# A fused two-layer gated cross-attention kernel: moving ScalarE's weight loads behind the context, the butterfly coefficients ahead of the first stores, and a semaphore of its own for two bias columns

## The chip, the core and the metric

The kernel runs on one NeuronCore of a Trainium2 chip. The metric is device time in microseconds. Before the change the median of three runs is 1378.38 us (1375.13 to 1380.36).

## The reference

Sixteen sequences `x` of 256 tokens by 256 features pass through four residual blocks. `ctx_1024` holds 77 context tokens per sequence.

```python
x = x + tanh(g_xattn[0]) * xattn0(layernorm(x), ctx, ...)  # 16 heads of 16, mask
x = x + tanh(g_ffn[0])   * ffn0(layernorm(x), ...)         # fp4 quantise, gate/up/down, 704 hidden
x = x + tanh(g_xattn[1]) * xattn1(layernorm(x), ctx, ...)  # layernorm of ctx, 16 heads of 64, rope, lengths
x = x + tanh(g_ffn[1])   * ffn1(layernorm(x), ...)         # W_exp, butterfly, gelu, butterfly, W_con
```

A butterfly is a product of ten sparse 1024 by 1024 stages, each with 512 blocks of 2 by 2 coefficients. `ffn1` adds the bias `b_exp` after `W_exp`, applies the up butterfly, adds `up_bias`, takes gelu, applies the down butterfly and multiplies by `W_con`.

## The kernel before, in words

The work has two parts. In a prologue, written out by hand, the weights are brought to the form that the loop needs. In the main part the sixteen sequences pass through stages a (the first two blocks) and b (the last two), staggered so that one sequence's b runs beside the next one's a. Each engine follows its own written list: BEGIN_PE, BEGIN_ACT, BEGIN_DVE, BEGIN_POOL and BEGIN_SP for the prologue and the first sequences, then ORDER_... for the loop. An engine runs its list strictly in order, and semaphores tie the lists together.

TensorE's list begins `kT k0 v0 uT bc a_T kN g k1_0 v1_0 a_q v1_1 dC a_s0`. These are:

- kT: the 1232 context rows (`ctx_n`, ten tiles) are transposed in five turns. Each turn waits for its block of the context (`ld_ctx[n]`).
- k0: eight turns multiply the transposed context by `wk0`. ScalarE evacuates each turn in two instructions (line 671) into one of three slots of `k0_ring`, and SyncE stores the slot in DRAM (line 447). From turn 3 on ScalarE waits, before it evacuates, for the store that last used the slot.
- v0: five turns multiply the context by `wv0`. ScalarE evacuates them into `v0_out`, and SyncE's `v0o` stores all five at once (lines 454 and 455).
- uT: `W_exp` is transposed into `wexpT`, four turns.
- bc: eight turns of 8-row and 16-row matmuls spread the butterfly coefficients, staged on 8 or 16 partitions, over 128 partitions. They wait for all twenty coefficient DMAs (`ld_stage`). VectorE's `bf_build` needs their result.
- a_T, kN: the transposes of the first sequence and of the normalised context. After them come g (a weight's transposes), k1 and v1 (the second block's keys and values), and uA, which multiplies `wexpT` with its bias column.

The turns go round four banks of PSUM. Turn u may start once turn u-4 is evacuated:

```python
if u >= 4:
    pe.wait_ge(pre_ev, u - 3)
```

ScalarE's list begins `loads kT k0 v0 uT bc kN a_T g`. Its `loads` issues six DMAs: two for `w_gate`, one for `W_exp`, two with 4-byte pieces for the bias columns `b_exp` and `up_b`, and one for `w_down` (lines 633 to 638). All evacuations stand behind them.

SyncE's list begins `loads k0_0 k0_1 k0_2 k0_3 a_x k0_4 loads2 v0o k0_5 k0_6 k0_7 loads3 a_k v1_0 k1_0`. Its `loads` issues 24 DMAs (lines 397 to 419): the identity, the first sequence, the context, `wk0` and `wv0`, small constants, `wq0` and `wo0`, the norm's vectors, the rotary table, a bias and the gates. `loads2` issues the twenty coefficient DMAs (lines 424, 427 and 429; 8 KB each) and then the second block's key and value weights (line 432). `loads3` brings `W_con` and biases (lines 436 to 441). `a_k` loads the first sequence's keys, after all eight k0 stores (line 518).

Of the kernel before, what the change touches and what calls it, by code (L numbers as in the profile page):

```python
# [6 lines left out]
P = 128  # L7
# [8 lines left out]
B, S, D = 16, 256, 256  # L16
# [141 lines left out]
def flamingo_kernel(nc, x, ctxt, lens, mask, g_xattn, g_ffn, w_q0, w_k0, w_v0, w_o0, w_gate, w_up, w_down,  # L158
# [4 lines left out]
    with es:  # L163
        def sb(name, shape, dt=F32):
            return es.enter_context(nc.sbuf_tensor(name, list(shape), dt))
# [4 lines left out]
        def sem(name):  # L170
            return es.enter_context(nc.semaphore(name))
# [32 lines left out]
        upb = sb("upb", [P, MF])  # L204
# [21 lines left out]
        def area(at, shape):  # L226
            n = math.prod(shape)
            letters = "abcd"[:len(shape)]
            return AR[:, at:at + n].rearrange(f"p ({' '.join(letters)}) -> p {' '.join(letters)}", **dict(zip(letters, shape)))
# [13 lines left out]
        wexpT = area(10072, (MF, D + 1))  # L243
# [82 lines left out]
        ld_g, ld_u, ld_d, ld_w1, ld_wq1, ld_stage, ld_wcon, ld_wexp = (  # L326
            sem(n) for n in ("ld_g", "ld_u", "ld_d", "ld_w1", "ld_wq1", "ld_stage", "ld_wcon", "ld_wexp"))
        dn_out, dn_in, up_out, up_in, row_out, row_in = (sem(n) for n in ("dn_out", "dn_in", "up_out", "up_in", "row_out", "row_in"))
        ld_ctx = [sem(f"ld_ctx{n}") for n in range(5)]
        xa_in, y_out = sem("xa_in"), sem("y_out")  # L330
        kv_var, kv_rstd, kv_n, kv_len, len_out, v0_done = (sem(n) for n in ("kv_var", "kv_rstd", "kv_n", "kv_len", "len_out", "v0_done"))
        k0_done, k1_done, v1_done = ([sem(f"{n}_done{r}") for r in range(3)] for n in ("k0", "k1", "v1"))
        k1_ps, k1_ready, bvo_ps, bvo_ev = (sem(n) for n in ("k1_ps", "k1_ready", "bvo_ps", "bvo_ev"))
# [28 lines left out]
        def schedule(eng, begin, order, step, prepare):  # L362

            order = [(n, int(o)) for n, o in (entry.split(":") for entry in order.split())]
            assert sorted(n for n, _ in order) == sorted(step)
            last = 3
            words = [(n, int(k or 0)) for n, _, k in (word.partition("@") for word in begin.split())]
            first = [(n, k) for n, k in words if n not in prepare]  # L370
            assert {n for n, _ in first} <= set(step) and set(prepare) <= {n for n, _ in words}
            offset = dict(order)
            assert all(k < last - offset[n] for n, k in first)
            for n, k in words:
                if n in prepare:
                    prepare[n]()
                else:
                    step[n](k)

            def written_out(i):  # L380
                for n, o in order:
                    if 0 <= i - o < B and (n, i - o) not in first:
                        step[n](i - o)

            for i in range(last):
                written_out(i)
            with eng.Fori(last, B) as i:
                for n, o in order:
                    step[n](i - o if o else i)
            for i in range(B, B + last):  # L390
                written_out(i)
# [3 lines left out]
        def _(sp):  # L395
            def loads():
# [20 lines left out]
                sp.dma_start(bk1[:, :, :], b_k1.rearrange("(g p e) -> p g e", p=P, e=2)).then_inc(ld_kn, 16)  # L417
                for n, gsrc in enumerate((g_xattn, g_ffn)):
                    sp.dma_start(gates[:, 2 * n:2 * n + 2], gsrc.partition_broadcast(P)).then_inc(ld_gate, 16)

            def loads2():
                for u, w in enumerate((up_w, dn_w)):
                    for t in range(4):
                        sp.dma_start(stage_lo[:, (4 * u + t) * 256:(4 * u + t + 1) * 256].rearrange("p (k r) -> p k r", r=4),
                                     w[3 + t].rearrange("(k l) a b -> l k (a b)", l=8)).then_inc(ld_stage, 16)
                    for t in range(3):
                        sp.dma_start(stage_hi[:, (3 * u + t) * 128:(3 * u + t + 1) * 128].rearrange("p (m r) -> p m r", m=MF),
                                     w[t].rearrange("(m h l) a b -> h m (l a b)", h=16, l=4)).then_inc(ld_stage, 16)
                        sp.dma_start(stage_top[:, (3 * u + t) * 128:(3 * u + t + 1) * 128].rearrange("p (k r) -> p k r", r=4),
                                     w[LO + t].rearrange("(k l) a b -> l k (a b)", l=16)).then_inc(ld_stage, 16)  # L430
                for dst, src in ((wk1, w_k1), (wv1, w_v1)):
                    sp.dma_start(dst[:, :, :], src.rearrange("(c p) n -> p c n", p=P)).then_inc(ld_kv1, 16)

# [130 lines left out]
            def done():  # L564
                sp.wait_ge(y_out, 16 * B + 16)

            schedule(sp, BEGIN_SP, ORDER_SP, {"a_x": a_x, "a_k": a_k, "a_v": a_v, "b_k": b_k, "b_v": b_v, "b_y": b_y},
                     {"loads": loads, "loads2": loads2, "loads3": loads3, "v0o": v0o, "lno": lno, "dn": dn, "up": up, "w1q": w1q, "row": row,
                      **{f"k0_{n}": k0(n) for n in range(8)}, **{f"k1_{n}": k1(n) for n in range(16)},
                      **{f"v1_{n}": v1o(n) for n in range(NT)}})  # L570
# [59 lines left out]
        @block.scalar  # L630
        def _(act):
            def loads():
                act.dma_start(raw_g[:, 0:IC - 1, :], w_gate[0:(IC - 1) * P].rearrange("(m p) n -> p m n", p=P)).then_inc(ld_g, 16)
                act.dma_start(raw_g[0:IR, IC - 1, :], w_gate[(IC - 1) * P:I0]).then_inc(ld_g, 16)
                act.dma_start(wexp[:, :, :], w_exp.rearrange("(c p) n -> p c n", p=P)).then_inc(ld_wexp, 16)
                act.dma_start(wexpT[:, :, D:D + 1], b_exp.rearrange("(m p o) -> p m o", p=P, o=1), allow_slow_non_contiguous=True).then_inc(ld_wexp, 16)
                act.dma_start(upb[:, :], up_b.rearrange("(m p) -> p m", p=P), allow_slow_non_contiguous=True).then_inc(ld_wexp, 16)
                act.dma_start(raw_d[:, :, :], w_down.rearrange("(c p) n -> p c n", p=P)).then_inc(ld_d, 16)

            def load_u():  # L640
# [8 lines left out]
            def copy(dst, src, s):  # L649
                nc.scalar.activation(dst, src, ACT.Copy).then_inc(s, 1)  # L650

            def turn(u):
                act.wait_ge(pre_ps, u + 1)
                return Sc[u % 4]

            def halves(bank):
                return bank[:, :].rearrange("p (m n) -> p m n", m=2)
# [48 lines left out]
                    copy(bfw[:, 2048 + 384 * n:2432 + 384 * n], turn(E["bc"] + 4 + n)[:, 0:384], pre_ev)  # L706

            def up_T():
                act.wait_ge(ld_wexp, 16 * 3)
                for n in range(4):  # L710
                    copy(wexpT[:, 2 * n:2 * n + 2, 0:D], halves(turn(E["uT"] + n)), pre_ev)

# [126 lines left out]
            def b_e(n):  # L839
                def piece(j):  # L840
                    act.wait_ge(b.e_ps, 4 * j + n + 1)
                    for m in (2 * n, 2 * n + 1):
# [11 lines left out]
                           **{f"a_gu{n}": a_gu(n) for n in range(4)}, **{f"a_hT{t}": a_hT(t) for t in range(T)},  # L854
                           **{f"b_e{n}": b_e(n) for n in range(4)}},
                     {"loads": loads, "load_u": load_u, "gates": gates_tanh, "kT": kT, "k0": k0, "v0": v0p, "kN": kN, "bc": bf_bc, "uT": up_T,
                      "g": fp4_T(wg_T, "g"), "u": fp4_T(wu_T, "u"), "d": fp4_dT, "dC": dn_C, "uA": up_A, "uB": up_B, "dB": dn_B,
                      "dA": dn_A, "uC": up_C, "bexp_ready": bexp_ready, **{f"v1_{n}": v1p(n) for n in range(NT)}})
# [3 lines left out]
        def _(pe):  # L862
            def mm(out_, lhsT, rhs, start, stop):
                return nc.tensor.matmul(out_, lhsT, rhs, start=start, stop=stop, skip_group_check=True)  # L864

            def tr(out_, in_, rows=P):
                return nc.tensor.transpose(out_, in_, ident[0:rows, 0:rows])  # L867

            def turn(u):
                if u >= 4:  # L870
                    pe.wait_ge(pre_ev, u - 3)
                if u == E["scores"]:
                    pe.wait_ge(a.sub, T)
                if u == E["scores1"]:
                    pe.wait_ge(a.sub, 2 * T)
                return Sc[u % 4]
# [86 lines left out]

            def up_T():
                pe.wait_ge(ld_id, 16)
                pe.wait_ge(ld_wexp, 16 * 3)
                for n in range(4):
                    bank = turn(E["uT"] + n)
                    for m in (2 * n, 2 * n + 1):
                        for c in range(C):  # L970
                            last = tr(bank[:, (m % 2) * D + c * P:(m % 2) * D + (c + 1) * P], wexp[:, c, m * P:(m + 1) * P])
                    last.then_inc(pre_ps, 1)
# [31 lines left out]

            def up_A():
                pe.wait_ge(bf_dense, 2)
                pe.wait_ge(pre_ev, E["uT"] + 4)
                for m in range(MF):
                    mm(turn(E["uA"] + m)[:, 0:D + 1], dense["A0"][:, m, :], wexpT[:, m, :], True, True).then_inc(pre_ps, 1)
# [789 lines left out]
```

## Time and profile before

| what | value |
|---|---|
| median of three runs | 1378.38 us |
| profiled execution | 1380.16 us |
| its span, first to last instruction | 1378.4 us |
| TensorE busy | 1291.0 us, 94% |
| VectorE busy | 1049.6 us, 76% |
| ScalarE busy | 495.4 us, 36% |
| GpSimd busy | 325.9 us, 24% |
| mean granted TensorE clock | 0.978 |
| moved by DMA | 52.93 MB, mean 38 GB/s |

Times in rows are in microseconds from the start of the span. PE is TensorE's matmuls, PEld its weight loads, DVE VectorE, ACT ScalarE, POOL GpSimd, SP SyncE. A q behind an engine's name marks instructions of its queue, such as DMA issues, which count as no busy time. PEclk is the granted TensorE clock: 1.00 is 2.4 GHz and 0.50 is 1.2 GHz. One matmul of the program in float32 shows as two instructions.

### The profile page before, as it was taken

To read this page: it belongs to the slowest core of one execution; us is meant where nothing else is said; L and a number is where in the kernel's file an instruction comes from. 1 tells how busy PE (TensorE), PEld (TensorE's weight loads), DVE (VectorE), ACT (ScalarE), POOL (GpSimd) and SP (SyncE) were. 2 spreads that over 40 slices of the span, in tenths; PEclk is the share of its full clock that TensorE was granted. 3 is DMA by queue.
4 is the path that set the end of the run, shared out by engine and by line. 5 is a ranking of instruction groups with operands and counts; after the bars stand their busy time and mean duration, and the time that the engine had idled before them with its cause. 6 is when DMAs were issued, how large, how long until landed. Compare 5 with 4: busy or idle time off the path is not lost.

```text
span 1378.4 us, 24120 instructions
## 1 busy us (share of the span) xinstructions
PE 1291.0 (94%) x8852; PEld 975.3 (71%) x8852; DVE 1049.6 (76%) x2022; ACT 495.4 (36%) x900; POOL 325.9 (24%) x297
## 2 busy tenths in 40 slices
PE   6788997999999999999999999999999999999887
PEld 5464675677777777777868677777777777777665
DVE  5587886878787878788887878787888887878531
ACT  4342231333343434334343434343434343343231
POOL 0010003141413223232322221314131322322120
PEclk9799998999999999999999999999999999999989
DMA  9827431101010101010010101010101010100000
GB/s 209 183 71 186 121 122 41 22 0 43 1 41 1 31 10 30 11 30 11 8 33 0 41 0 41 0 41 0 41 0 40 1 30 11 30 11 17 10 9 8
DMA packets 95572, 52.93 MB, mean 38 GB/s; under 512 B 66321, under 2 KB 90177, under 8 KB 95282
## 3 DMA queue, kind: packets, MB, share of 16 engines
q1 hardware_dynamic: 91442, 49.26, 14.8%
q10 hardware_dynamic: 4096, 3.22, 0.8%
q8 instruction: 21, 0.34, 0.1%
q14 instruction: 13, 0.11, 0.0%
HBM read 32.28 MB, written 20.18 MB: 38 GB/s over the span
## 4 chain that ended last, share of the span: by engine, by line
PE 70%; DVE 12%; issue 5%; DMA 5%; ACT 4%; SPq 2%; POOL 1%; DVEq 0%; ACTq 0%; POOLq 0%
PE psB L864 41%; PE psA L864 21%; PE psB L867 6%; DVE sm L1532 3%; DMA xa<-in_x 3%; ACT AR L650 2%; DVE AR L1523 2%; DVE nm L1521 2%; ACT AR L775 1%; PE psA L867 1%; DVE XB L1538 1%; DMA scr_v<-v 1%; POOL AR L615 1%; DMA xb<-in_L_xattn_W_v 1%; DMA scr_v<-xb 1%
## 5 line engine op out<-in xcount | busy, mean ns | idle before, releaser
L615 POOL TENSOR_TENSOR AR<-AR,rl 128x1232 f32<-128x1232 f32 x64 | 143.3, 2249 | 621.7 <-DVE rl L1534 621.7
L650 ACT ACTIVATE AR<-psB 77x512 f32<-77x512 f32 (+2 forms) x256 | 135.0, 565 | 189.4 <-PE psB L867 152.0
L867 PE MATMUL psB<-ident,AR 128*77 128x128 f32 (+2 forms) x1024 | 152.0, 285 | 22.9 <-ACT AR L650 14.2
L867 PEld LDWEIGHTS psB<-ident,AR 128*77 128x77 f32 (+2 forms) x1024 | 112.1, 145 | 74.3 <-ACT AR L650 34.7
L864 PE MATMUL psB<-wo,AR 128*128 128x256 f32 x640 | 149.1, 384 | 1.7
L864 PEld LDWEIGHTS psB<-wo,AR 128*128 128x128 f32 x640 | 117.9, 190 | 22.7 <-ACT AR L650 5.1
L775 ACT ACTIVATE AR<-AR 128x1232 f32<-128x1232 f32 x64 | 78.8, 1231 | 150.7 <-DVE AR L1523 150.7
L864 PE MATMUL psB<-AR,wexp 128*128 128x256 f32 x512 | 121.0, 386 | 0.7 <-ACT AR L650 0.7
L864 PE MATMUL psB<-wcon,AR 128*128 128x256 f32 x512 | 117.3, 382 | 0.9 <-ACT AR L843 0.9
L1521 DVE TENSOR_REDUCE nm<-psA 128x16 f32<-128x1232 f32 x64 | 91.1, 1423 | 31.0 <-PE psA L864 31.0
L864 PE MATMUL psA<-xT_b,wq 128*128 128x256 f32 x512 | 113.1, 379 | 0.0
L1662 DVE SCALAR_TENSOR_TENSOR AR<-psA,bq,rope 128x256 f32<-128x256 f32 x256 | 104.7, 475 | 6.5 <-PE psA L864 5.7
L864 PEld LDWEIGHTS psB<-AR,wexp 128*128 128x128 f32 x512 | 97.2, 195 | 15.9 <-ACT AR L650 1.1
L864 PEld LDWEIGHTS psB<-wcon,AR 128*128 128x128 f32 x512 | 95.9, 190 | 17.2 <-ACT AR L843 1.3
L864 PEld LDWEIGHTS psA<-xT_b,wq 128*128 128x128 f32 x512 | 100.3, 196 | 10.3 <-issue 0.2
L809 ACT ACTIVATE AR<-psB 128x352 f32<-128x352 f32 x64 | 29.7, 464 | 197.3 <-PE psB L864 197.3
L1532 DVE TENSOR_REDUCE sm<-AR 128x16 f32<-128x1232 f32 x64 | 91.5, 1430 | 6.2 <-ACT AR L775 6.0
L864 PE MATMUL psB<-wd_T,AR 128*128 128x256 f32 (+1 forms) x384 | 94.3, 387 | 0.0
L1523 DVE TENSOR_TENSOR AR<-psA,nm 128x1232 f32<-128x1232 f32 x64 | 92.2, 1441 | 2.2
L864 PE MATMUL psB<-wg_T,xT_a 128*128 128x352 f32 x256 | 89.3, 472 | 1.4 <-DVE AR L1607 0.7
L864 PE MATMUL psB<-wu_T,xT_a 128*128 128x352 f32 x256 | 87.2, 464 | 0.0
L864 PEld LDWEIGHTS psB<-wd_T,AR 128*128 128x128 f32 (+1 forms) x384 | 70.2, 189 | 19.0 <-issue 10.6
(163 smaller groups left out, 1984.6 us busy)
## 6 DMA issues: line engine op xcount, KB each, us to landing
scr_k<-AR SPq DMA_DIRECT2D x24, 308.0 KB, 3.0
v<-scr_v SPq DMA_DIRECT2D x16, 308.0 KB
kr<-scr_k SPq DMA_DIRECT2D x16, 308.0 KB, 3.6
xa<-in_x SPq DMA_DIRECT2D x16, 256.0 KB, 3.0
out<-XB SPq DMA_DIRECT2D x16, 256.0 KB, 2.2
scr_v<-v SPq DMA_DIRECT2D x12, 256.0 KB, 3.5
kp<-scr_k SPq DMA_DIRECT2D x16, 154.0 KB, 2.9
scr_v<-xb SPq DMA_DIRECT2D x6, 256.0 KB, 3.0
```

The costliest lines, as they stand in the source:

```text
L615: nc.gpsimd.tensor_tensor(p_[t], p_[t], bc(rl[:, t, :].rearrange("p (r h) -> p r h", r=4), 3, K), ALU.mult).then_inc(s.pn, 1)
L650: nc.scalar.activation(dst, src, ACT.Copy).then_inc(s, 1)
L775: nc.scalar.activation(p_(t), p_(t), ACT.Exp).then_inc(s.p, 1)
L809: nc.scalar.activation(th[:, n % 2, :], A0[:, 0:HB], ACT.Tanh, scale=0.5).then_inc(a.th, 1)
L864: return nc.tensor.matmul(out_, lhsT, rhs, start=start, stop=stop, skip_group_check=True)
L867: return nc.tensor.transpose(out_, in_, ident[0:rows, 0:rows])
L1521: st.did(V.tensor_reduce(out=m4, axis=AX_X, op=ALU.max, negate=True, in_=scores4))
L1523: V.tensor_tensor(p_[t], scores4, bc(m4, 3, K), ALU.add).then_inc(s.sub, 1)
L1532: st.did(V.tensor_reduce(out=sm[:, t, :].rearrange("p (r h) -> p r h", r=4), in_=p_[t], axis=AX_X, op=ALU.add))
L1538: V.scalar_tensor_tensor(out=dst, in0=bank[:, 0:D], scalar=tg[:, gate:gate + 1], in1=src, op0=ALU.mult, op1=ALU.add).then_inc(done, 1)
L1662: last = V.scalar_tensor_tensor(out=rt[:, g % 2, f], in0=Sc[g][:, e * S:(e + 1) * S], scalar=bq1[:, g, e:e + 1], in1=rope[:, r, :], op0=AL ...
```

## The change

ScalarE's `loads` first waits until the fourth block of the context has landed. The two bias DMAs signal on a new semaphore, `ld_bias`, so that the transposes of `W_exp` wait only for `W_exp`, and `up_A`, which reads the bias column, waits for the biases. ScalarE's own wait for the three DMAs goes. The twenty coefficient DMAs move from `loads2` to the end of SyncE's `loads`, which puts them ahead of the stores k0_0 to k0_4.

```diff
-        xa_in, y_out = sem("xa_in"), sem("y_out")
+        xa_in, y_out, ld_bias = sem("xa_in"), sem("y_out"), sem("ld_bias")
...
                 for n, gsrc in enumerate((g_xattn, g_ffn)):
                     sp.dma_start(gates[:, 2 * n:2 * n + 2], gsrc.partition_broadcast(P)).then_inc(ld_gate, 16)
-
-            def loads2():
                 for u, w in enumerate((up_w, dn_w)):
                     for t in range(4):
                         sp.dma_start(stage_lo[...], w[3 + t]...).then_inc(ld_stage, 16)
                     for t in range(3):
                         sp.dma_start(stage_hi[...], w[t]...).then_inc(ld_stage, 16)
                         sp.dma_start(stage_top[...], w[LO + t]...).then_inc(ld_stage, 16)
+
+            def loads2():
                 for dst, src in ((wk1, w_k1), (wv1, w_v1)):
...
             def loads():
+                act.wait_ge(ld_ctx[3], 16)
                 act.dma_start(raw_g[:, 0:IC - 1, :], ...).then_inc(ld_g, 16)
...
-                act.dma_start(wexpT[:, :, D:D + 1], b_exp...).then_inc(ld_wexp, 16)
-                act.dma_start(upb[:, :], up_b...).then_inc(ld_wexp, 16)
+                act.dma_start(wexpT[:, :, D:D + 1], b_exp...).then_inc(ld_bias, 16)
+                act.dma_start(upb[:, :], up_b...).then_inc(ld_bias, 16)
...
             def up_T():
-                act.wait_ge(ld_wexp, 16 * 3)
...
                 pe.wait_ge(ld_id, 16)
-                pe.wait_ge(ld_wexp, 16 * 3)
+                pe.wait_ge(ld_wexp, 16)
...
             def up_A():
                 pe.wait_ge(bf_dense, 2)
+                pe.wait_ge(ld_bias, 32)
```

## Rows read from the trace of the kernel before

**Rows 1.** Chain of waits in order of time, to 60 us: start, duration, what.

```profile
15.42 17.39 PE psA L864 x72
...
34.56 7.33 issue
41.89 12.28 PE psA L864 x16
54.17 1.05 PE psB L867 x4
```

**Rows 2.** Timeline, SyncE's queue: start, duration, engine, line, out<-in, count.

```profile
15.86 0.99 SPq L419 DMA_DIRECT2D gates<-in_g_ffn  x1
...
18.71 5.54 SPq L447 DMA_DIRECT2D scr_k<-AR  x5
...
24.30 2.46 SPq L424 DMA_DIRECT2D AR<-in_L_ffn_up_weights  x4
...
37.18 0.43 SPq L429 DMA_DIRECT2D AR<-in_L_ffn_down_weights  x1
...
38.18 0.61 SPq L429 DMA_DIRECT2D AR<-in_L_ffn_down_weights  x1
```

**Rows 3.** Windows: stretch, length, busy PE PEld DVE ACT POOL; PEclk, DMA share, GB/s.

```profile
20.00:22.00 2.00, 2.00 (x9) 1.45 (x8) 2.00 (x8) 0.62 (x2) 0.00 (x0) 1.00 1.11 365
36.00:38.00 2.00, 0.00 (x0) 0.00 (x0) 2.00 (x8) 0.00 (x0) 0.00 (x0) 0.88 0.54 15
...
46.00:48.00 2.00, 2.00 (x4) 0.67 (x3) 0.00 (x0) 0.87 (x2) 0.00 (x0) 0.50 1.02 371
...
57.00:58.00 1.00, 1.00 (x7) 1.00 (x6) 1.00 (x5) 1.00 (x4) 0.00 (x0) 0.50 1.15 132
58.00:60.00 2.00, 1.62 (x14) 1.26 (x13) 1.93 (x13) 2.00 (x6) 0.00 (x0) 1.00 1.20 117
...
128.00:130.00 2.00, 2.00 (x5) 1.01 (x4) 1.12 (x3) 0.00 (x0) 0.00 (x0) 0.58 0.18 16
```

**Rows 4.** Timeline, ScalarE: the same columns, in brackets the idle time before.

```profile
4.04 6.74 ACTq L638 DMA_DIRECT2D wd_T<-in_L_ffn_w_down  x1
...
21.70 0.93 ACT L671 ACTIVATE AR<-psA,head 128x308 f32<-128x308 f32 x2 [1.38 <-DMA scr_k<-AR]
...
56.16 4.17 ACT L688 ACTIVATE AR<-psA,lnb,lng 128x256 f32<-128x256 f32 x9 [1.47 <-PE psA L867]
```

**Rows 5.** DMA issues in 0 to 24 us: KB each, us from issue to landing.

```profile
scr_k<-AR SPq DMA_DIRECT2D x5, 308.0 KB, 2.9
AR<-in_ctx SPq DMA_DIRECT2D x4, 256.0 KB, 8.7
...
gates<-in_g_ffn SPq DMA_DIRECT2D x1, 1.0 KB, 5.5
...
ident<-c_ident SPq DMA_DIRECT2D x1, 64.0 KB, 2.3
```

**Rows 6.** DMA issues in 24 to 45 us.

```profile
scr_k<-AR SPq DMA_DIRECT2D x3, 308.0 KB, 7.8
```

**Rows 7.** Timeline, TensorE's matmuls of k0, v0 and uT.

```profile
15.42 8.62 PE L864 MATMUL psA<-AR,x 128*128 128x308 f32 x32 [1.21 <-DMA xb<-in_L_xattn_W_v]
...
23.91 8.90 PE L864 MATMUL psA<-xb,AR 128*128 128x256 f32 x40
...
32.65 1.91 PE L867 MATMUL psA<-ident,wexp 128*128 128x128 f32 x16
```

**Rows 8.** Timeline: TensorE goes on after a later wait.

```profile
123.60 0.77 PE L867 MATMUL psA<-ident,wexp 128*128 128x128 f32 x2 [4.40 <-ACT v L650]
```

**Rows 9.** Timeline: later issues of SyncE, and the first scores on TensorE.

```profile
39.88 0.47 SPq L454 DMA_DIRECT2D scr_v<-AR  x1
...
59.42 1.24 SPq L518 DMA_DIRECT2D kp<-scr_k  x1
...
76.55 0.69 PE L864 MATMUL psA<-maskneg,identb 128*128 128x308 bf16 x4 [0.89 <-ACT wcon L650]
```

More of the change, by code:

```diff
@@ L635, in loads @@
                 act.dma_start(wexp[:, :, :], w_exp.rearrange("(c p) n -> p c n", p=P)).then_inc(ld_wexp, 16)
-                act.dma_start(wexpT[:, :, D:D + 1], b_exp.rearrange("(m p o) -> p m o", p=P, o=1), allow_slow_non_contiguous=True).then_inc(ld_wexp, 16)
-                act.dma_start(upb[:, :], up_b.rearrange("(m p) -> p m", p=P), allow_slow_non_contiguous=True).then_inc(ld_wexp, 16)
+                act.dma_start(wexpT[:, :, D:D + 1], b_exp.rearrange("(m p o) -> p m o", p=P, o=1), allow_slow_non_contiguous=True).then_inc(ld_bias, 16)
+                act.dma_start(upb[:, :], up_b.rearrange("(m p) -> p m", p=P), allow_slow_non_contiguous=True).then_inc(ld_bias, 16)
                 act.dma_start(raw_d[:, :, :], w_down.rearrange("(c p) n -> p c n", p=P)).then_inc(ld_d, 16)
```

## The prediction

> **What bounds the kernel now.** I read the page first: TensorE is busy for 94% of the span. Nothing in the loop is touched, so the change can only move the moment at which the loop's work begins. The chain of waits in order of time shows where the start is lost [rows 1]. The reader is to see one unbroken stretch of TensorE work from 15.42 to 34.56 us (k0, v0, uT), then 7.33 us in which it waits for nothing that the profile names, and then bc for 12.28 us. The wait is for the coefficients. The timeline of SyncE's queue shows their twenty issues from 24.30 to 38.79 us, behind the first stores [rows 2], and bc starts 3.1 us after the last one. Last I read windows. The clock falls during the wait (0.88 over 36 to 38 us) and stays at 1.2 GHz through all of bc [rows 3]. From bc's end on TensorE has only short waits until the loop, so I carry a shift of bc's end to the end of the kernel one for one. If a later wait absorbs part of it, the result is smaller than the sum in either direction.
>
> **What goes.** With the coefficients first in SyncE's order the 7.33 us wait before bc disappears. The half clock in bc can go too: bc's 12.28 us at 1.2 GHz would be 6.14 us at 2.4 GHz, a second gain of up to 6.1 us.
>
> **What comes: the stores of k0 are late.** SyncE issues in order. Today its 24 loads end at 16.85 us (15.86 + 0.99) and the first k0 store is issued at 18.71 [rows 2]. Now twenty DMAs stand between. ScalarE has three slots, so the evacuation of turn k0_3 needs the landing of store k0_0. Even today each later turn waits for its slot, 1.38 us in the row shown [rows 4]. Turns k0_7 and v0_0 on TensorE need the evacuations of k0_3 and k0_4. TensorE therefore stops after k0_6, and all of v0, uT and bc stand behind it.
>
> When does store k0_0 land? From the first coefficient issue to the start of bc is 41.89 - 24.30 = 17.6 us. Beginning at 16.85 this ends at 34.4. Two things come on top. The queues still hold other loads at that time: the gates' DMA, issued at 15.86, needs 5.5 us to land where the identity on an empty queue needs 2.3, a backlog of up to 3.2 us [rows 5], and the DMA share at 20 to 22 us is 1.11 with 365 GB/s [rows 3]. Between nothing and 3.2 us I take 2, because the k0 stores that share this stretch today are gone from it. The store's own 308 KB at some 350 GB/s are 0.9 us. That gives 37.3 us. The ends are these. If SyncE issues it at 16.85 + 14.49 = 31.3 and it lands after the 2.9 us of the early stores [rows 5], it is there at 34.2. With the full backlog it is 38.5. I lean to the late side because the coefficient transfers look bound by their many 16-byte pieces and not by the issues: at 36 to 38 us the DMA share is 0.54 at 15 GB/s [rows 3], and stores issued behind bulk loads took 7.8 us [rows 6].
>
 The 7.8 us against 2.9 us agrees with it.
>
> **The sum.** The durations are from [rows 4] for the evacuation and [rows 7] for TensorE.
> - store k0_0 lands: 37.3
> - evacuation of k0_3, two instructions, 0.93: 38.2
> - k0_7, four of the thirty-two instructions, 4 x 8.62 / 32 = 1.08: 39.3
> - v0, 8.90, and uT, 1.91: 50.1
> - extra time at half clock: TensorE has waited again, so the clock is down when it resumes. Today it rises at 58.0, 3.9 us after the transposes begin at 54.17 [rows 1, 3]. After the wait that ends at 123.60 it rises at about 129.7, since 128 to 130 shows 0.58 [rows 3, 8], which is 6.1 us. Half of 3.9 to 6.1 us is 1.9 to 3.1; I take 2.5: 52.6
> - bc at full clock, 6.14: 58.8
>
> Today bc ends at 41.89 + 12.28 = 54.17. The end of bc comes 4.6 us later. A little comes back: the a_T transposes (1.05 us at half clock) and the first turn of kN now run at full clock before ScalarE's kN evacuation at 56.16 [rows 1, 4], worth about 0.9 us. Net: 3.7 us slower. The profiled execution has a span of 1378.4 and its own time is 1380.16, 1.8 us above the median of the runs shown. Put on the median, 1378.4 + 3.7 gives 1382 us.
>
> **Edits counted at nothing.** The wait in ScalarE's `loads`. Behind it stand six DMA issues, and behind these all evacuations. Today the six end at 10.78 us, the last one alone holding the queue for 6.74 us [rows 4], so they take up to 10.8 us from the start of the span. SyncE's 24 issues in 16.85 us are 0.7 us apart, the fourth context block, its sixth, is issued by about 4.2 us, and lands 2.3 to 8.7 us later [rows 5], at 6.5 to 12.9. ScalarE is then free at 17 to 24 us, and k0 begins 4.6 us later as it does today (15.42 - 10.78), at 22 to 28, against 15.42. Seven turns of 1.08 us end at 29 to 36 us. That is before the 38.2 us at which k0_3's slot is served. So the 6 to 13 us that ScalarE loses at the start are hidden by the late store. If that cover went, they would be the next bound. The context landing sooner is hidden in the same way. The split of the semaphores saves nothing either: uT follows v0 without a gap today [rows 1], and `up_A` comes even later. VectorE gets its constants sooner, but `bf_build` waits for bc.
>
> SyncE's later items: `v0o` waits for the last v0 evacuation, today issued at 39.88, then at about 52.0, 12 us later. If all behind it shifts alike, the keys' load moves from 59.42 to 71.5 and lands some 3 us after; the first scores move from 76.55 to 80 [rows 9]. That leaves some 5 us, so I count nothing.
>
> **Rivals.**
> 1. *bc stays at 1.2 GHz* (this is the slower side). In bc the matmuls have 8 or 16 rows. Today the clock does not rise in 12.28 us of them although the window 46 to 48 is busy to the full, while the 128-row transposes raise it in 3.9 us [rows 3]. If they also let it fall, bc pays up to 6.1 us more, and the 0.9 us are not won: 4.6 + 6.1 = 10.7, so 1389 us; with the fall halfway 1386. Against it: v0 and uT bring 10 us of dense work ahead of bc, and it needs some time to fall. It decides from the moment the clock falls within bc. The Trainium skill (TensorE: Matmul & The Clock Gate, section "Part 1: The HAM clock gate") has the clock follow how busy the array was lately. If any matmul counts as busy, bc would keep the full clock and the forecast stands; the row at 46 to 48 us, all busy at 0.50, speaks against so simple a reading.
> 2. *The coefficients go out fast.* With ScalarE silent at first, the twenty could be bound by issue alone: the cheapest took 0.43 us, with the gap 0.47 [rows 2], so 9.4 us in all. Issued by 26.3, the store lands at 29.2, 8.1 us before my value, and the change gains 4.4 us. If the short wait also leaves the clock up, another 2.5: 6.9, so 1371.5 to 1374. The 0.54 share at 15 GB/s and the first four's 2.46 us speak against it.
> 3. *The lateness is absorbed.* ScalarE's and SyncE's stores set a wait of 4.40 us before 123.60 [rows 8]. If that wait is set by something that the shift does not move, the loss shrinks to nothing: 1378.4. Against it: its stores wait on TensorE's own results.
>
> **Chances.** The forecast 0.50 (its own range 1379 to 1384, from landings at 34.2 and 38.5 and the two half-clock ends), rival 1 0.28, rival 2 0.10, rival 3 0.12. What a measurement can tell from no change is about 0.5%, or 6.9 us: below 1371.5 or above 1385.3. Faster comes only from the best of rival 2: 0.06. Slower comes from rival 1 and from the forecast with a later landing than 38.5 us: 0.33. Same: 0.61. The range that should hold 8 in 10 is 1374 to 1390.
>
> **What would show it.** Each step has its place in the profile of the changed kernel. SyncE's queue should show the twenty issues from about 17 to 31 us, and the first scr_k store right behind them. ScalarE's line 671 should show an idle time of 8 us or more before its fourth pair, released by the store. TensorE should stop between about 30 and 38 us, start v0 at half clock, run from there through uT into bc without a gap, and end bc near 58.8. The clock windows over bc decide rival 1. The prediction is wrong if TensorE's stop comes elsewhere (in kT, behind ScalarE's issues), if store k0_0 lands before 33 us, or if the first scores wait for the keys.

## The result, and the profile after

The changed kernel takes 1387.6 us (median of 12 runs, 1381.52 to 1391.31) against 1380.32 us for the kernel before (12 runs, 1375.04 to 1385.38). The ratio is 1.0056, 95% interval 1.0034 to 1.0078. That is 7.7 us slower, 4.7 to 10.8; the two medians differ by 7.3. A later set of runs on another occasion gave 1385.52 us and a ratio of 1.0051 (1.0031 to 1.0071). The forecast was 1382 us with a range of 1374 to 1390: the direction and this range held, but the loss was twice the forecast of 3.7 us, outside the forecast's own range of 1379 to 1384, and just over the 6.9 us from which the prediction called a result slower (its chance for that was 0.33).

The profiled execution of the changed kernel took 1381.52 us, the shortest of its twelve, with a span of 1379.7 us. The page:

```profile
PE 1287.6 (93%) x8852; PEld 976.5 (71%) x8852; DVE 1049.6 (76%) x2022; ACT 495.8 (36%) x900; POOL 325.9 (24%) x297
...
PEclk8799998999999999999999999999999999999899
```

TensorE's busy time is as before within 0.3%, and the first digit of the clock is 8 where it was 9.

The timeline of the changed kernel's prologue, all engines (start, duration, engine, line, operation, in brackets the idle time before and what ended it):

```profile
10.96 6.30 ACTq L639 DMA_DIRECT2D wd_T<-in_L_ffn_w_down  x1
...
14.73 8.45 SPq L422 DMA_DIRECT2D AR<-in_L_ffn_up_weights  x4
...
19.99 8.53 PE L864 MATMUL psA<-AR,x 128*128 128x308 f32 x28
...
29.98 1.90 SPq L427 DMA_DIRECT2D AR<-in_L_ffn_down_weights  x1
...
32.92 4.92 SPq L447 DMA_DIRECT2D scr_k<-AR  x5
...
35.40 0.93 ACT L672 ACTIVATE AR<-psA,head 128x308 f32<-128x308 f32 x2 [10.07 <-DMA scr_k<-AR]
...
36.47 2.39 PE L864 MATMUL psA<-AR,x 128*128 128x308 f32 x4 [7.96 <-ACT AR L672]
...
38.65 10.76 PE L864 MATMUL psA<-xb,AR 128*128 128x256 f32 x40
...
49.25 1.91 PE L867 MATMUL psA<-ident,wexp 128*128 128x128 f32 x16
...
51.09 7.24 PE L864 MATMUL psA<-AR 8*128 8x512 f32 x16
...
60.32 4.59 ACT L689 ACTIVATE AR<-psA,lnb,lng 128x256 f32<-128x256 f32 x10 [1.47 <-PE psA L867]
...
64.26 1.24 SPq L518 DMA_DIRECT2D kp<-scr_k  x1
...
80.71 0.69 PE L864 MATMUL psA<-maskneg,identb 128*128 128x308 bf16 x4 [0.89 <-ACT wcon L651]
```

The rows answer to [rows 2, 4, 7 and 9]. SyncE begins the coefficients at 14.73 us and issues the first k0 store at 32.92, where it did so at 18.71 before. ScalarE, which has nothing to evacuate into, sits idle for 10.07 us before the fourth k0 turn. TensorE stops for 7.96 us and goes on with k0_7 at 36.47. From there it runs through v0, uT and bc without a gap. The wait of 7.33 us ahead of bc [rows 1] is gone, and bc takes 7.24 us where it took 12.28. It ends at 58.33. The first scores follow bc's end by 22.38 us, as before (80.71 and 58.33; 76.55 and 54.17 [rows 9]). Here are the windows of the same execution (stretch, length, busy PE, PEld, DVE, ACT and POOL, then PEclk, DMA share and GB/s):

```profile
12.00:14.00 2.00, 0.00 (x0) 0.00 (x0) 1.82 (x9) 0.00 (x0) 0.00 (x0) 0.50 1.10 357
...
38.00:40.00 2.00, 2.00 (x6) 1.41 (x5) 0.00 (x0) 1.39 (x4) 0.00 (x0) 0.50 0.86 222
44.00:46.00 2.00, 2.00 (x11) 1.75 (x10) 0.00 (x0) 0.60 (x2) 0.00 (x0) 1.00 0.73 297
54.00:56.00 2.00, 2.00 (x7) 1.01 (x6) 0.00 (x0) 1.65 (x3) 0.00 (x0) 1.00 1.03 327
56.00:58.00 2.00, 2.00 (x5) 0.72 (x3) 0.00 (x0) 0.98 (x2) 0.00 (x0) 0.57 1.03 326
58.00:60.00 2.00, 2.00 (x9) 1.75 (x9) 1.08 (x9) 0.49 (x1) 0.00 (x0) 0.50 1.12 161
```

The clock is at 1.2 GHz from 12 us, while TensorE waits for ScalarE, and at 38 to 40 us once more, behind the stop. It is back at 2.4 GHz at 44 us. It falls inside bc, between 56 and 58, though TensorE is busy for the whole of that window.

### The profile page after: what moved, and what is told of

The parts are those of the page before. It is cut to its first block, busy times and chain, and to the rows that moved or that the text cites. A ratio compares the mean times of both kernels' runs of the same rounds, so it can differ in the third digit from the quotient of the medians.

```text
span 1379.7 us, 24119 instructions
## 1 busy us (share of the span) xinstructions
PE 1287.6 (93%) x8852; PEld 976.5 (71%) x8852; DVE 1049.6 (76%) x2022; ACT 495.8 (36%) x900; POOL 325.9 (24%) x297
## 4 chain that ended last, share of the span: by engine, by line
PE 69%; DVE 12%; DMA 5%; issue 5%; SPq 5%; ACT 4%; POOL 1%; DVEq 0%; ACTq 0%; POOLq 0%
PE psB L864 41%; PE psA L864 20%; PE psB L867 6%; DVE sm L1533 3%; DMA xa<-in_x 3%; ACT AR L651 2%; DVE AR L1524 2%; DVE nm L1522 2%; ACT AR L775 1%; DVE XB L1539 1%; PE psA L867 1%; DMA scr_v<-v 1%; POOL AR L615 1%; SPq L422 1%; DMA scr_v<-xb 1%
```

## The experiments

**Why 7 us and not 4: more executions of both kernels.** The first comparison of traces gave 4.2 us (58.33 against 54.17 at bc's end), which is not what was timed. So both programs were profiled again.

again_before (no edit):

> The kernel before once more. My theory: bc takes 12.28 us again, since the 7 us wait ahead of it always brings the clock down, and its end lies within 1 us of 54.2; the spread of this kernel comes from its last 80 us alone. Rival: its bc varies as well, 8 to 12 us, and then the profile at hand overstates what the change could win there.

1378.97 us, ratio 1.0005 (0.9985 to 1.0026). Its bc starts at 38.22 and not at 41.89, so my theory that its end repeats within 1 us fell. The timeline of this execution, k0 on TensorE, SyncE's coefficient issues and bc:

```profile
15.11 10.89 PE L864 MATMUL psA<-AR,x 128*128 128x308 f32 x32 [0.90 <-DMA xb<-in_L_xattn_W_v]
...
24.30 2.35 SPq L424 DMA_DIRECT2D AR<-in_L_ffn_up_weights  x4
...
29.79 2.89 SPq L424 DMA_DIRECT2D AR<-in_L_ffn_down_weights  x4
...
35.20 1.34 SPq L429 DMA_DIRECT2D AR<-in_L_ffn_down_weights  x1
...
38.22 10.19 PE L864 MATMUL psA<-AR 8*128 8x512 f32 x16 [1.83 <-issue]
```

again_after (no edit):

> The changed kernel once more, for the spread between executions of one program. My theory: what the instructions wait for repeats (TensorE stops before k0_7 until 36 us, bc follows uT without a gap), but the moment at which the clock falls within bc does not, so bc takes anything from 6.2 to 12.3 us (7.24 in the profile at hand), and the time above the profiled 1381.5 us lies in stretches at 1.2 GHz, in bc and at the end. Rival (a wait that the profile at hand does not have, for a late DMA for instance, is usual in this kernel): bc's end or the loop's start is later by several us with the same clock.

1385.52 us. The timeline of this execution, SyncE's stores of k0, then k0_7 and bc on TensorE:

```profile
30.93 6.76 SPq L447 DMA_DIRECT2D scr_k<-AR  x5
...
36.54 2.39 PE L864 MATMUL psA<-AR,x 128*128 128x308 f32 x4 [6.85 <-ACT AR L672]
...
50.83 7.57 PE L864 MATMUL psA<-AR 8*128 8x512 f32 x16
```

Here the wait's end repeats within 0.1 us, and bc takes 7.57 us. The theory held for the waits. That time above the fastest run lies in stretches at 1.2 GHz this profile can't show, as its execution (1380.98 us) is itself the fastest of the nine. Two more profiles of the kernel before and one of the changed kernel followed (no edits).

> The kernel before, a third profile. In the first, the four down coefficient DMAs of line 424 held SyncE's queue for 4.41 us and bc began at 41.89; in the second 2.89 us and 38.22. My theory now: the start of bc follows the last coefficient issue by some 2 to 3 us and lies nearer to 38.2 than to 41.9 in most executions, so the first profile was a late one and the loss of the change, taken against the usual bc end of 48 to 51 us, is 7 to 9 us and not 4. Rival: 41.9 is the usual start and 38.2 the exception; then two more looks show bc's end at 54 and the 7 us need another cause, later in the kernel.

Timeline of this execution, the four down coefficient DMAs and bc:

```profile
29.28 3.65 SPq L424 DMA_DIRECT2D AR<-in_L_ffn_down_weights  x4
...
39.74 12.28 PE L864 MATMUL psA<-AR 8*128 8x512 f32 x16 [3.90 <-issue]
```

> The kernel before, a fourth profile, for the same question: bc's start within 1 us of 38.2 and its end at 48 to 51 by my theory, 41.9 and 54.2 by the rival.

The same two rows of the timeline of this one:

```profile
29.34 2.79 SPq L424 DMA_DIRECT2D AR<-in_L_ffn_down_weights  x4
...
37.99 10.68 PE L864 MATMUL psA<-AR 8*128 8x512 f32 x16 [2.04 <-issue]
```

> The changed kernel, a third profile. TensorE's stop before k0_7 ended at 36.5 and bc at 58.3 and 58.4 in the first two. My theory: bc's end within 2 us of 58.3 again, since the first store goes out behind the same twenty DMAs in every execution. Rival: it varies as much as the kernel before, 53 to 60.

Timeline of this execution of the changed kernel, bc:

```profile
49.80 8.34 PE L864 MATMUL psA<-AR 8*128 8x512 f32 x16
```

The four executions of the kernel before end bc at 54.17, 48.41, 52.02 and 48.67 us, mean 50.8. The three of the changed kernel end it at 58.33, 58.40 and 58.14, mean 58.3. The difference is 7.5 us, and the timed loss is 7.7 and 7.0 us. It reaches the loop. As a mark of where the loop begins I take a wait of TensorE near 320 us that all the kernels have. It comes at 325.44, 318.89, 322.37 and 319.27 us in the kernel before, mean 321.5, and at 327.89, 328.78 and 328.86 in the changed one, mean 328.5. In the timelines of the fourth profile of the kernel before and of the changed kernel this mark reads:

```profile
319.27 1.12 PE L867 MATMUL psB<-ident,AR 128*77 128x128 f32 x8 [0.34 <-ACT AR L650]
```

```profile
327.89 1.12 PE L867 MATMUL psB<-ident,AR 128*77 128x128 f32 x8 [0.34 <-ACT AR L651]
```

The wait ahead of bc, 7.33 us in the profile that the prediction was read from, was 1.83, 3.90 and 2.04 us in the others. The reader is to see two things that vary in the kernel before. One is how long the coefficient DMAs hold SyncE's queue: the four down ones of line 424 hold it for 2.89, 3.65 and 2.79 us here and for 4.41 us in the profile that the prediction was read from, and the last of the twenty issues ends at 36.54, 37.28 and 36.23 us here and at 38.79 there. That profile had the latest bc of the four. The other is k0 on TensorE: 8.62 us there [rows 7], 10.89, 10.44 and 10.61 us here. So uT also ended 1.3 to 1.8 us later here, which shortens the wait but moves no work of bc. Why k0 differs is read only from its pace: here TensorE shows 5 to 7 instructions of k0 in each window of 2 us up to 20 us and 9 or 10 in the next ones, while the clock column reads 1.00 in all of them. The expectations for the last two held in their starts (39.74 is nearer to 38.2 than to 41.9, and 37.99 is within 1 us of 38.2), but the third ended bc at 52.02, outside the 48 to 51 us given. "Usual" is a spread of 4 us and not one value.

**The two edits apart.**

e1_scalar_wait_only, the changed kernel with the coefficients back behind store k0_4 (it keeps ScalarE's wait and the new bias semaphore):

```diff
+            def loads2():
                 for u, w in enumerate((up_w, dn_w)):
...
-            def loads2():
                 for dst, src in ((wk1, w_k1), (wv1, w_v1)):
```

> ScalarE's wait for the context and the bias semaphore stay, the coefficient DMAs go back behind store k0_4. My theory (the changed kernel loses by the coefficients ahead of the k0 stores; ScalarE's late start is hidden there): here nothing hides ScalarE's late start. k0 begins at about 20.0 us as in the changed kernel (15.42 before), the coefficients go out some 4.6 us later than in the kernel before, bc ends about 58.5 at the half clock (54.17 before), so about 4 us slower than before, for another reason than in the changed kernel. Rival (ScalarE's wait costs nothing anywhere, the context's earlier landing pays for it): bc ends at 54 and the time is that of before.

1383.56 us, ratio 1.0039 (1.0016 to 1.0063): slower, as the theory said. Its timeline, k0 and bc on TensorE and between them SyncE's first coefficient issues:

```profile
19.84 10.69 PE L864 MATMUL psA<-AR,x 128*128 128x308 f32 x32
...
29.16 2.83 SPq L424 DMA_DIRECT2D AR<-in_L_ffn_up_weights  x4
...
46.62 12.28 PE L864 MATMUL psA<-AR 8*128 8x512 f32 x16 [5.71 <-issue]
```

k0 starts at 19.84 us, and with it everything behind: the coefficient issues, which stand behind store k0_4, begin at 29.16 instead of 24.30, bc starts at 46.62 and ends at 58.90, at half clock. ScalarE's wait, with no more than the bias semaphore beside it, moves bc's end as far as the whole change does.

e2_coefs_only, the kernel before with only the coefficients moved (`loads2` begins at the key and value weights):

> Only the coefficient DMAs move ahead of the stores; ScalarE issues its loads at once as in the kernel before. My theory: TensorE starts k0 at 15.4 and then stops before k0_7 until store k0_0 has landed, at 35 to 38 us, since the loads are later by the sharing (they end at 16.9 instead of 14.7). bc ends at 58 to 61, 4 to 7 us slower than before, the loss of the changed kernel or 1 to 2 us more. Rival (ScalarE's late start is the loss): k0_7 comes without a long stop, bc ends by 54, same time as before or faster.

1386.39 us, ratio 1.0049 (1.0030 to 1.0067). Its timeline, SyncE's first coefficient issues, then k0_7 and bc on TensorE:

```profile
16.40 4.70 SPq L422 DMA_DIRECT2D AR<-in_L_ffn_up_weights  x4
...
34.30 2.39 PE L864 MATMUL psA<-AR,x 128*128 128x308 f32 x4 [8.98 <-ACT AR L671]
...
47.35 8.82 PE L864 MATMUL psA<-AR 8*128 8x512 f32 x16
```

TensorE stops for 8.98 us ahead of k0_7 and bc ends at 56.17. This is 2.0 us behind the first profile of before, less than the 4 to 7 us expected, and 5.4 us behind the mean of the four; the mark near 320 us comes at 328.51, 7.0 us behind. So each edit alone loses, by 0.39% and 0.49%, and both together by 0.51 to 0.56%. They don't add up: with the store late, a late k0 costs nothing more.

e6_bias_only, the bias semaphore alone:

> The kernel before with the bias columns on their own semaphore alone. Both theories expect nothing that can be told: uT follows v0 without a gap before, so bc still ends near 54.2 us and the time stays within 0.3% of before.

1380.98 us, ratio 1.0010 (0.9990 to 1.0031), bc from 38.20 to 50.48 us. Nothing that can be told in the time; bc's end was given near 54.2 and falls among the four of the kernel before instead.

**The suspected wait taken away.** Eight slots for the k0 turns, one each, so that no evacuation waits for a store. The slots lie where nothing else is written until later, and what is written there later waits for the stores.

```diff
-        k0_ring = area(5120, (3, 2, KB * K))
+        k0_ring = [area(16224 + 616 * n, (2, KB * K)) for n in range(4)] + [area(5120 + 616 * n, (2, KB * K)) for n in range(3)]
...
+        k0_ring.insert(4, XB[:, 0:616].rearrange("p (e n) -> p e n", e=2))
...
-                    if n >= 3:
-                        act.wait_ge(k0_done[n % 3], 16 * (n // 3))
```

e3_after_8slots, on the changed kernel:

> The changed kernel with a slot of its own for each of the eight k0 turns, so no evacuation waits for a store. My theory: TensorE runs k0, v0, uT and bc from 20.0 us without a stop: 8.6 + 8.9 + 1.9 + 6.1, with part of k0 at half clock about 1 us more, bc ends at 46 to 47 against 58.3 in the changed kernel: 12 us faster than it, 7 to 8 us faster than before. If something else than the store held the changed kernel, it stays near 1385 us.

1378.94 us, ratio to the kernel before 1.0011 (0.9993 to 1.0028). Its timeline, k0 and bc on TensorE:

```profile
20.49 10.28 PE L867 MATMUL psA<-AR,x 128*128 128x308 f32 x32
...
41.09 8.90 PE L867 MATMUL psA<-AR 8*128 8x512 f32 x16
```

The stop is gone: k0, v0, uT and bc run without a break and bc ends at 49.99, 8.3 us ahead of the changed kernel. That is less than the 12 expected, since k0 took 10.28 us and bc 8.90 us, and k0 began 0.5 us later. The clock falls in bc (0.64 over 44 to 46 us); k0 ran at half pace until about 24 us (5 instructions in 22 to 24 us, 9 in 24 to 26), though the clock column reads 1.00 in both windows. It removes the whole loss and wins nothing.

e4_coefs_8slots, the same eight slots with the coefficients moved and ScalarE's loads issued at once, as in the kernel before (the bias columns too share the old semaphore, for which e6 shows no difference that can be told):

> The kernel before with the coefficients ahead of the stores and eight slots, ScalarE's loads at once. With the store's cover gone, ScalarE's late start is what is left of the change: k0 from 15.4, uT ends at 34.6, the coefficients land at 35 to 37, bc ends at 42 to 43: 3 to 4 us faster than the variant with ScalarE's wait, 11 us faster than before (about 1369). Rival (ScalarE's wait pays for itself by the faster landing of the coefficients): the two variants are equal.

1370.94 us, ratio 0.9947 (0.9925 to 0.9968): 7.3 us faster than the kernel before and 8.0 us faster than e3. Its timeline, k0, bc and a later wait on TensorE:

```profile
14.83 8.56 PE L867 MATMUL psA<-AR,x 128*128 128x308 f32 x32 [0.87 <-DMA xb<-in_L_xattn_W_v]
...
33.70 7.85 PE L867 MATMUL psA<-AR 8*128 8x512 f32 x16
...
64.38 1.13 PE L867 MATMUL psA<-XB,AR 128*128 128x256 f32 x4 [2.18 <-ACT v L653]
```

k0 starts at 14.83 and bc ends at 41.55, 8.4 us ahead of e3. With its cover gone, ScalarE's wait costs 8 us in the timed medians, not the 3 to 4 expected. In these two executions it is 5.7 us by the start of k0, 1.7 us by a slower k0 and 1.05 us by bc.

e4_look2, the same kernel profiled once more:

> The variant with the coefficients first, eight slots and ScalarE's loads at once, a second profile. Its first showed TensorE waiting 2.18 us at 64.4 us for a late store, with 6.8 us at 1.2 GHz behind it, in an execution 6 us above its median. My theory: the wait is there in some executions only, bc's end stays at 41 to 44 us and the loop starts 6 to 10 us ahead of the kernel before. Rival: the wait is always there and the lead at the loop's start is 6.3 us as in the first.

Timeline of this execution, k0 and bc on TensorE:

```profile
15.00 10.51 PE L867 MATMUL psA<-AR,x 128*128 128x308 f32 x32 [0.78 <-DMA xb<-in_L_xattn_W_v]
...
35.82 8.76 PE L867 MATMUL psA<-AR 8*128 8x512 f32 x16
```

Here bc runs from 35.82 to 44.58, later than the 41 to 44 us given, and only 5.4 us ahead of e3: k0 took 10.51 us and bc 8.76, as in e3. So of the 8.4 us only the 5.5 us of k0's start repeat. The wait ahead of dC is 0.69 us where it was 2.18, so it varies. The mark ahead of the loop comes at 317.02 us, and at 319.11 in the first profile, against the mean of 321.5 before. The lead there is 3.4 us, less than the 6 to 10 expected and less than the 7.3 us timed; both profiled executions (1377.1 and 1375.8 us) lie above the median. In e3 the mark is at 322.35, so the lead of e4 over e3 there is 3.2 and 5.3 us, against 8.0 us timed. Where the rest comes from is open.

e5_late_biases, e4 with five loads moved behind the first sequence's values (`loads4` after `a_v`):

> The variant with the coefficients first, eight slots and ScalarE's loads at once, with the last five loads of loads3 (three biases and two vectors of 128 KB, 50.4 to 57.2 us in SyncE's queue there) moved behind the first sequence's values. There TensorE waits 2.18 us for a k1/v1 evacuation behind a late store at 64.4 and the lead of 12.6 us at bc's end shrinks to 7.8 at 83 us. My theory: SyncE is then 7 us earlier at the keys' load and the first v1 store, the wait goes and with it the stretch at 1.2 GHz behind it, 2 to 5 us faster than 1370.9. Rival: the lead is lost to VectorE's building of the butterfly matrices, which starts only at bc's end; then the wait moves to VectorE and the time stays within 1 us of 1370.9.

1371.68 us (6 runs), ratio 0.9943 (0.9921 to 0.9965). The wait at 64 us is gone, bc ran from 35.84 to 44.65 us, and the time is that of e4. The rival was right on the time; that the wait moved to VectorE was not shown. A wait moved to somewhere ahead of the loop would show in the mark near 320 us, and that is early, at 314.30 us. In this one execution the loop begins 2.7 and 4.8 us ahead of the two of e4, and yet the median of the runs is no lower. An early mark is thus not a shorter time by itself.

## Why the prediction was right or wrong

- **The baseline of the sum failed.** The step "Today bc ends at 41.89 + 12.28 = 54.17. The end of bc comes 4.6 us later" has the right new end (58.8 forecast; 58.33, 58.40 and 58.14 measured) and the wrong old one. It read one execution, and that had the latest bc of four (mean 50.8). With 50.8 the same sum gives 8.0 us at bc's end, against 7.5 measured there and 7.7 and 7.0 timed. The half clock in bc, counted as 6.1 us to win, is part of it: with the shorter wait the clock fell only during bc in two of the four, which then took 10.19 and 10.68 us.
- **The late store, right.** TensorE stops ahead of k0_7, ScalarE waits for store k0_0 and all of v0, uT and bc stand behind it. The store's landing, given as 37.3 us within 34.2 to 38.5, came at 35.3, 2.0 us earlier. SyncE's queue was held longer than I gave it (to 32.87, not 31.3), by 8.45 us for the first four coefficient DMAs, and the store then landed 2.4 us after its issue.
- **The ring order rule.** The Trainium skill (DMA: Bandwidth & Descriptors, section "Queues, rings and completion order") has a queue's descriptors consumed in order on each DMA engine, though a later one may finish its write before an earlier one; "unable to pass" was more than that. The late end that I drew from it, 38.5 us, was not reached: in the three executions of the changed kernel the store landed at 35.3, 35.4 and 35.1 us. It was issued at 32.92, 30.93 and 32.24 and needed 2.4, 4.5 and 2.9 us. So in the first the lateness showed as held issues alone, and in the second in part behind the issue. That the landing repeats while the issue moves by 2 us fits a backlog ahead of the store, which no run isolates.
- **TensorE's stretch, right in size.** From k0_7's start to bc's end 21.86 us were measured. The prediction had 1.08 + 8.90 + 1.91 + 2.5 + 6.14 = 20.5. k0_7 and v0 took 1.31 and 1.86 us more than at full clock (3.2 against the 2.5 given), bc 1.10 us more. That the new end of bc came within 0.5 us of 58.8 is in part luck: the stretch was 1.3 us too short and the landing 2.0 us too late.
- **kN's 0.9 us, wrong.** The first k1 matmuls follow bc's end by 7.1 us before (61.27) and after (65.42), as the clock is down again by then (0.50 over 58 to 60 us).
- **ScalarE's wait, right that it is hidden.** The six issues end at 17.26 us (17 to 24 given), k0 starts at 19.99 (22 to 28 given, since the 4.6 us put between the two were 2.7), ahead of the late store. e2, without ScalarE's wait, loses as much as the changed kernel (ratio 1.0049 against 1.0056 and 1.0051). The prediction had it as the next bound, with 6 to 13 us, once the cover goes; 8.0 us lie between the medians of e3 and e4.
- **SyncE's later items, right that they cost nothing.** The keys' load moved to 64.26 (71.5 given), as the second `v0o` store held the queue for 0.63 us where it was 3.51.
- **Rival 1** (bc at half clock, 1389 or 1386 us) lies at the measured time, but for another reason. The clock does fall inside bc, and it costs 1.1 to 2.2 us (7.24 to 8.34 against 6.14). The Trainium skill (TensorE: Matmul & The Clock Gate, section "Part 1: The HAM clock gate") lets the clock follow how busy the array was. In this trace the window 56 to 58 us, busy to the full with a clock of 0.57, shows that being busy alone did not keep the clock here. **Rival 2** was refuted by 8.45 us for four issues and a landing at 35.3 us where it needed 29.2. **Rival 3** (the lateness is absorbed) was too: the mark ahead of the loop is at 327.89, 328.78 and 328.86 us against a mean of 321.5, 7.0 us later.

## What to carry to other kernels

A load moved ahead of a store in one queue delays whoever waits for that store's buffer: count the slots before the order is changed, and give the slots first. Here the reorder lost 0.5%, the same reorder with a slot per turn, and without ScalarE's wait, gained 0.5%. Where one edit can hide another, each must be timed alone, and a sum that ends in a difference of a few microseconds needs more than one execution for both of its ends.

## What the runs showed of the hardware

The same 20 DMAs of 8 KB held SyncE's queue for 12.2 to 14.5 us in the four executions of the kernel before, and for 18.1, 16.6 and 18.0 us in the three of the changed one, where they run beside ScalarE's bulk loads. In e2, where ScalarE's loads are issued before them, it was 14.1 us. Most of the excess falls on the eight of line 424 (422 in the changed kernel), which bring 512 pieces of 16 bytes each to 8 partitions. The six of line 429 have the same pieces for 16 partitions, and most of them took 0.43 us.

In the last 80 us, which the change does not touch, the stretches at 1.2 GHz differ from execution to execution of one program. Windows of 1290 to 1365 us, of the third and then of the fourth profile of the kernel before:

```profile
1290.00:1365.00 75.00, 60.22 (x359) 46.87 (x358) 25.16 (x53) 19.64 (x32) 16.09 (x16) 0.77 0.01 4
```

```profile
1290.00:1365.00 75.00, 62.52 (x397) 50.93 (x398) 22.70 (x42) 21.71 (x37) 14.70 (x15) 0.87 0.01 4
```

The clock is 0.77 in one and 0.87 in the other. From the mark ahead of the loop to the end they take 1057.4 and 1050.6 us. A single pair of profiles can't tell an effect of a few microseconds in the total; marks in the prologue can, if several executions are read for each kernel: the mark near 320 us alone spreads over 6.6 us in the kernel before.
